# Blank fill of the slot table in eight pieces, these and the second attention's early loads issued one a step through the product-key stage

**Profiler page.** One profiled execution on the slowest core, in us unless ns is written; L12 is line 12 of the kernel. 1 busy time (PEld: TensorE's weight loads), 2 busy tenths in 40 slices (PEclk: granted clock), 3 DMA queues, 4 the chain that ended last, 5 costly groups with the idle time before them and its releaser, 6 DMA issues. The chain is left out here.

```text
span 1837.3 us, 46084 instructions
## 1 busy us (share of the span) xinstructions
PE 1685.2 (92%) x17752; PEld 1402.7 (76%) x17752; DVE 1412.1 (77%) x5177; ACT 519.6 (28%) x901; POOL 133.4 (7%) x181
## 2 busy tenths in 40 slices
PE   3999997679999999999999999999978899999668
PEld 2888886458888888888888888888866688787545
DVE  5677775858888888888888888788891788888744
ACT  1444442521221231122123212212201344343212
POOL 2000000000000000000000000000000211122234
PEclk7999997779999999999999999999978899999879
DMA  8111113760000000000000000000001222232131
GB/s 280 57 51 51 51 43 121 71 71 2 19 16 5 19 20 2 20 19 14 7 19 19 3 19 19 20 2 13 14 13 43 42 75 79 74 103 65 57 114 58
DMA packets 67246, 82.37 MB, mean 45 GB/s; under 512 B 16203, under 2 KB 58901, under 8 KB 66534
## 3 DMA queue, kind: packets, MB, share of 16 engines
q1 hardware_dynamic: 55174, 58.53, 12.7%
q0 software_dynamic: 7712, 16.88, 3.1%
q10 hardware_dynamic: 4160, 4.19, 0.7%
HBM read 59.32 MB, written 25.30 MB: 46 GB/s over the span
## 5 line engine op out<-in xcount | busy, mean ns | idle before, releaser
L934 PE MATMUL pe_ps_o<-pe_up,pb_hid 128*128 128x256 f32 x2048 | 450.2, 381 | 1.4 <-DVE pb_hid L1176 1.4
L934 PEld LDWEIGHTS pe_ps_o<-pe_up,pb_hid 128*128 128x128 f32 x2048 | 388.3, 191 | 53.6 <-DVE pb_hid L1176 1.6
L1016 ACT ACTIVATE pb_hid<-pe_ps_h,pe_back 128x512 f32<-128x512 f32 x256 | 175.8, 687 | 434.9 <-PE pe_ps_h L911 434.9
L911 PE MATMUL pe_ps_h<-pe_x_hi,pe_down_hi 128*128 128x256 f16 x1024 | 283.1, 276 | 3.9 <-issue 2.8
L911 PE MATMUL pe_ps_h<-pe_x_hi,pe_down_lo 128*128 128x256 f16 x1024 | 282.0, 275 | 4.3 <-issue 4.3
L911 PE MATMUL pe_ps_h<-pe_x_lo,pe_down_hi 128*128 128x256 f16 x1024 | 282.0, 275 | 0.0
L1176 DVE TENSOR_TENSOR pb_hid<-pb_hid,pe_ps_w 128x512 f32<-128x512 f32 x256 | 164.4, 683 | 113.1 <-PE pe_ps_w L924 112.6
L396 PEld LDWEIGHTS a_ps_v<-a_vals_bd,a_pT 128*128 128x128 f32 x1280 | 186.2, 191 | 31.4 <-issue 2.3
L396 PE MATMUL a_ps_v<-a_vals_bd,a_pT 128*128 128x136 f32 (+1 forms) x1280 | 191.3, 281 | 0.3 <-ACT a_pT L475 0.2
L924 PEld LDWEIGHTS pe_ps_w<-pe_cols,pe_rows 64*128 64x128 f16 x8192 | 132.3, 97 | 73.6 <-issue 73.6
L372 PE MATMUL a_ps_s<-a_keys_bd,a_qT 128*128 128x308 f32 (+1 forms) x512 | 177.1, 428 | 3.1 <-DVE a_pr L550 2.7
(11 more groups left out here) (226 smaller groups left out, 2337.0 us busy)
## 6 DMA issues: line engine op xcount, KB each, us to landing
slots_d<-in_blank SPq DMA_DIRECT2D x1, 4160.0 KB, 67.4
a_x_all<-in_x ACTq DMA_DIRECT2D x4, 1024.0 KB, 14.8
a_xa<-in_x POOLq DMA_DIRECT2D x32, 128.0 KB, 2.3
a_xr<-in_x SPq DMA_DIRECT2D x32, 128.0 KB, 2.1
pb_hid<-in_down SPq DMA_DIRECT2D x1, 4096.0 KB, 18.5
x<-a_xo SPq DMA_DIRECT2D x32, 128.0 KB, 1.7
pe_x<-x SPq DMA_DIRECT2D x16, 256.0 KB, 3.1
pe_up<-in_up SPq DMA_DIRECT2D x1, 4096.0 KB, 12.5
```

The costliest lines, as they stand in the source:

```text
L911: last = pe.matmul(ps_h[:, g % 2, j, :], w_part[:, c, f, :], x_part[:, p, c, :], start=(c == 0 and n == 0), stop=(c == DC - 1 and n == 2))
L934: last = pe.matmul(ps_o[:, q, :], hid[:, p, f, q * P:(q + 1) * P], up[:, f, :], start=(f == 0), stop=(f == NF - 1))
L1016: act.activation(hid[:, p, 2 * g:2 * g + 2, :], ps_h[:, g % 2], ACT.Gelu, scale=back[:, 0:1]).then_inc(hid_ready, 1)
```

**Starting point.**

| what | value |
| --- | --- |
| median of 3 runs (lowest, highest) | 1837.88 us (1836.5, 1839.14) |
| the profiled execution: its time, its span | 1839.01 us, 1837.3 us |
| busy over the span: PE, PEld, DVE, ACT | 92%, 76%, 77%, 28% |
| DMA share in slices 8 to 10 of 40 (321 to 459 us) | 0.7, 0.6, 0.0 |
| granted clock of TensorE, slices 5 to 10 | 0.9, 0.9, 0.7, 0.7, 0.7, 0.9 |
| the blank fill: size, issue to landing | 4160 KB, 67.4 us |
| the first of the four tiles (`ea_cT`, 308 KB), issue to landing | 65.0 us |

**Task.**

```python
x = x + xattn0(_layernorm(x), ctx)
# product keys: 8 heads, 2 x 64 keys, the best 8 of 64 sums of each head, 4096 experts of one row
s1, i1 = top_k(sim1, K); s2, i2 = top_k(sim2, K)
fs, pk = top_k(s1[..., :, None] + s2[..., None, :], K)
hidden = gelu(einsum('btd,bthkd->bthk', xn, expert_down[fi])) * relu(fs)
x = x + einsum('bthk,bthkd->btd', hidden, expert_up[fi])
x = x + xattn1(_layernorm(x), ctx, mask)
# routed experts: one expert a token, its slot the running count, C = N // E = 512 slots
idx = argmax(softmax(x @ Wr + br)); pos = cumsum(one_hot(idx)) * one_hot(idx)
x = x + combine(expert_ffn(dispatch(_layernorm(x))))
```

**Patch.** The fill becomes eight transfers of 512 rows, and the semaphore that counts it is waited for at eight times the value. The queue's loop over pairs 0 to 12 is written out, and one of the twelve transfers (eight pieces, then the four tiles) is issued at the end of each of its first twelve turns, behind the store of pair m and the load of the residual of pair m + 1.

```diff
             load(1)
             load(2)
             residual(0)
-            for dst, src, done in also:
-                sp.dma_start(dst, src).then_inc(done, 16)
-            with sp.Fori(0, PAIRS - 3) as m:
-                sp.wait_ge(y_ready, m + 3)
-                sp.nop(nofuse=True)
-                sp.dma_start(x[:], pair_of(x_in, m + 3)).then_inc(x_loaded, 16)
-                sp.wait_ge(summed, m * 2 + 2)
-                sp.nop(nofuse=True)
-                sp.dma_start(pair_of(x_out, m), xo[:]).then_inc(stored, 16)
+            for m in range(PAIRS - 3):
+                load(m + 3)
+                store(m)
                 residual(m + 1)
+                for dst, src, done in also[m::PAIRS - 3]:
+                    sp.dma_start(dst, src).then_inc(done, 16)
...
-            pool.wait_ge(self.filled, 16)
+            pool.wait_ge(self.filled, 16 * E8)
...
-                                also=[(slots_d, me["blank"].broadcast_to([E8 * CAP, ROW]), filled)]
+                                also=[(slots_d[k * CAP:(k + 1) * CAP, :], me["blank"].broadcast_to([CAP, ROW]), filled)
+                                      for k in range(E8)]
                                 + early.loads(ctxT, a1[2], a1[1], a1[4]))
```

**After the run.** New time over old: 0.9916, so faster.

The kernel takes 1823.4 us after the change (median of 4 executions, 1820.47 to 1823.89) against 1837.19 us before (1836.36 to 1839.14). These medians differ by 13.8 us. The ratio on record, which is not the quotient of the two medians, is 0.9916 with a 95% interval of 0.9904 to 0.9928: faster by 0.8%, which is 15.4 us of 1837.19. The profiled execution took 1823.0 us, its span is 1821.3 us against 1837.3 us.

What follows compares the result with a forecast made beforehand. The prediction took TensorE to set the pace where the change acts: 1837.9 us less 13.8 us of removed stops plus 4 us for the pieces gives 1828.1 us, predicted as 1828 us, range 1822 to 1838 us.

Steps and rivals of the forecast that it cites:

- step 0 would go from 76.8 to about 64.0 us: Product-key stage, first step: without the fill's stops of TensorE it loses its excess of 12.8 us.
- the stops were code arriving late behind the fill: TensorE in step 0: waits of 9.6 us in six and 7.1 us in two, read as instructions delayed by the fill.
- one packet of instructions in 42 us under the fill: Instruction-loading queue beside TensorE's stops: one packet in 42 us, against 71 in 620 us later, a sign of late code.
- the longest of its six waits: TensorE in step 0: a 4.0 us wait, counted among the 9.6 us of stops under the fill.
- about 1 us was to be had before step 0: Before step 0: PE also stopped, but VectorE's winners ended last, so only about 1 us would be removed.
- each piece would cost 0.5 us: Steps 1 to 8: eight pieces, each 8.4 us of full DMA engines, mostly hidden; an estimated charge of 4 us in all.
- a fetch would be held up and yet hidden: Under a piece: a fetch delayed at most 8.4 us is mostly covered by code on hand, a packet lasting about 8.7 us.
- the price might go with the DMA time alone: Alternative for the pieces: each costs an eighth of 13.8 us and nothing is gained; no separate chance given.
- The way to slower that was named: Each piece holds a TensorE or VectorE-winners fetch 4.0 us, 32 us in all, ending at 1856 us; slower by over 0.2%: 0.07.

**Why the prediction was right in its cause and short in its size.**

The main cause of the gain: the fill held the DMA engines for 67 us, and in that time TensorE's own instructions came late: each of its stops ended 1.3 to 1.5 us after a packet of instructions had landed. The stops and the low clock that followed them cost 12.2 us in step 0 (76.79 us before, 64.63 us after) and 2.3 us in the stretch before it. The change moves the fill to the end of a step's rounds, where the outputs follow and TensorE needs little code, and there it costs nothing. With the eight pieces put back to back at the old place the kernel took 1841.95 us, no faster than the kernel before the change (1840.77 us in that session); with only the four tiles put back it took 1823.71 us, as fast as with the whole change. So the fill and the place of it are the cause, not the cut and not the tiles.

Point by point:

- That step 0 would go from 76.8 to about 64.0 us, read from the spacing of the selT copies: right. It went to 64.6 us, 12.2 us of the 12.8 us forecast.
- That the stops were code arriving late behind the fill: borne out. One block of 254 counted instructions lies between two stops (127 matmuls and 127 weight loads before the change, 126 and 126 with the whole fill moved to step 1), and with the fill in four pieces early in the rounds TensorE stood still for up to 10.6 us, until a packet had come. Two of the signs that the forecast gave were weaker than it took them to be. It set one packet of instructions in 42 us under the fill against one in 8.7 us later, but the same stretch moved only two without the fill. And the longest of its six waits, 4.0 us of 9.6 us, was a wait for VectorE that is still there after the change (3.6 us).
- That about 1 us was to be had before step 0, since VectorE's winners ended last there: mis-sized, and its reason was wrong. TensorE ended last, 1.9 us after the winners; the stretch became 2.3 us shorter (42.81 to 40.50 us).
- That each piece would cost 0.5 us, 4 us in all: this is the term that failed. The pieces cost nothing: the 14 steps from step 1 to step 15 took 897.3 us with them and 897.5 us without. That a fetch would be held up and yet hidden was right: the packet that comes 39 to 41 us after the selT copy without a piece came at 45 to 47 us behind one, and at 53 to 54 us behind a piece of twice the size, and neither delay cost a step any time. The estimate took the mean rate of instruction packets, one in 8.7 us, for the rate under a piece. But TensorE starts 97 matmuls in 5 us in the rounds and 25 in the outputs, so a block lasts some 7 us in the one and 26 us in the other (128 matmuls at either rate), and about half of each piece falls on the outputs.
- That the price might go with the DMA time alone, an eighth of 13.8 us a piece, with nothing gained: wrong for the same reason. The way to slower that was named, 4 us for each piece, did not happen either, but it is real at another place: eight pieces issued early in the rounds cost 2.6 us each (20.5 / 8) and the kernel took 1846.04 us, slower than before (1839.49 us in that session).

The sum, with measured terms, is 12.2 + 2.3 + 0.2 us for the stage, 14.7 us, where 9.8 us was forecast. The two profiled spans differ by 16.0 us. The rest, 1.3 us, is 1.8 us behind the last selT copy less a start of the stage that was 0.5 us later. This last stretch took 488.8 to 491.1 us in the traces of eight kernels whose code for it differs only in the value that one semaphore is waited for; the kernel after the change had the shortest (488.8 us), the one with only the tiles put back, whose fill lies at the same place, the longest (491.1 us). So these 1.8 us are scatter between executions and no effect of the change, and the part of the spans' difference that goes beyond the stage's gain is luck.

**What to carry to other kernels.**

A long transfer that nobody waits for can still set the pace: look for an engine that stops with no releaser while the DMA engines are full, and count its instructions between two stops. If they come to one and the same number in different code, the engine is waiting for code, and a bulk transfer belongs where that engine works through few, long instructions. Where the trace lists the packets of the instruction queue, see whether each stop ends just after one has landed; this is the most direct sign. Cutting the transfer helps only in so far as it lets the pieces be put there: four pieces of 18 us cost nothing at the end of the rounds and 34 us within them.

**What the runs showed of the hardware.**

- The price of the same 4160 KB fill went from nothing (four or eight pieces at the end of the rounds) over 14.5 us (one piece before step 0) to 26 us (one piece in step 1) and 34 us (four pieces early in the rounds), at 53 to 68 GB/s in the windows that hold little else. These rates are a fraction of the 214 GB/s that were moved when the tiles came through at 395 to 400 us before the change.
- With eight pieces in the rounds only the even steps lost time. The loop over steps has two steps in its body and jumps back before steps 4, 6 and so on, which even without any piece take 64.6 us against 63.8 us; in the trace after the change these steps have one packet of instructions more, some 5 us after the selT copy, and with a piece in the way it is this packet that came late. The Trainium skill ("Runtime: NRT & Kernel Launch", section "Instruction fetch mechanics") says that a taken branch whose target is not in the two blocks at hand breaks the sequential prefetch, and that the engine then waits for the target's block. The pattern agrees with that, but no run here took the loop away. Step 2, the first in the loop, lost 3.7 us as well, and the piece was issued 3.1 to 3.4 us after the copy in steps 4, 6 and 8 but 0.7 us after it in the odd ones, so the two sorts of steps differ in more than the jump.
- The stops cost more than their own length: in step 0 before the change 7.7 us of extra idle time came with 4.5 us of extra busy time at a mean granted clock of 0.87 (0.95 after). With one of four pieces early in the rounds TensorE stood still from 506.5 to 517.1 us; the granted clock was 0.77 of full speed from 507 to 512 us and 0.50, the lower of its two levels, from 512 to 517 us.
- TensorE has little code on hand. At none of the 16 stops over 1 us had it started more than 538 matmuls and weight loads since the start of the last packet of its instruction queue, where one packet's worth is some 256. So about two packets' worth is what it lived on while the next packet was late.
- The busy share of the DMA engines is a poor measure of the harm. With the whole fill in step 1 the share was 0.33 from 472 to 492 us and 0.99 from 521.9 to 534.1 us, at 67 and 65 GB/s. Why the packets' time differs so at one rate stays open.
